# Where a gathering engine rests: a pause behind every row gather, or a long one behind every six

## The chip, the cores and the metric

One core of one Trainium2 chip runs the whole program. The metric is the device time of one execution in microseconds (us); before the change it is 2441.01 us, the median of 3 runs (2437.29 to 2442.39). Engine names in the profile: PE is TensorE, DVE VectorE, ACT ScalarE, POOL GpSimd, SP SyncE.

## The reference

A graph of 6250 nodes with 128 features each and 106,250 edges (sorted by target node). It runs three graph convolutions and one message network. Cut to what is computed:

```python
h = relu(layernorm(x))                                    # 6250 x 128
def sage(h, l):                                           # three of these
    agg = segment_sum(h[src], dst) / max(degree, 1)
    return agg @ W_l[l].T + b_l[l] + h @ W_r[l].T
h1 = relu(sage(h, 1)); h2 = relu(sage(h1, 2)) + h1
x  = x + sage(h2, 3)
h  = relu(layernorm(x))
msg = silu(concat(h[src], edge_attr) @ mw1 + mb1)         # one message per edge
agg = segment_sum(msg, dst)
x  = x + h + silu(concat(h, agg) @ uw1 + ub1) @ uw2 + ub2
```

## The kernel before

The node table of each layer lies in HBM (`table[l]`, one row per node), and the loop variable `l` counts four stages: `l` = 0, 1 and 2 are the three convolutions, `l` = 3 is the message network. The features and the accumulator `acc` stay in SBUF, transposed, for all nodes.

A stage has to add, for every edge, the row of its source node to its target node. Edges stand 128 to a tile, and three tiles (`BT = 3`) are a block, so there are 277 blocks (`NB`). For a block GpSimd issues three indirect DMAs (L772, `gath<-table,src_sb`), each fetching the 128 rows that one tile's edges name. TensorE then multiplies each gathered tile by a one-hot matrix that VectorE made (L1459), which sums the rows by target node into a window of 31 nodes (`sum_block`, L1005, in the first stage L1008 and L1012), and VectorE adds the window to `acc` (L1469).

In the first three stages only part of the edges goes this way: the others are summed as a dense product with counts of edges between nodes (`dense_step`, L1055 and L1063; the counts are made in the first stage, L1024 and L1027). So stage 0 gathers 117 blocks, stages 1 and 2 gather 77 each, and stage 3 all 277: 351, 231, 231 and 831 indirect DMAs, 1644 in all. In stage 3 the gathered row is added to the product of the edge features (L1085) by VectorE (`add_features`, L1553), ScalarE takes the silu of it (L943), and only then comes `sum_block`.

GpSimd's queue is the loop at L762 to L777, the same for all four stages. Before a block's first gather it waits until the block seven earlier has given its buffer back (`LAPS = 7`: `block_summed` of TensorE in stages 0 to 2, `pre_ready` of VectorE in stage 3). Then, for each of the three tiles, it issues the gather and behind it a memset of the small tile `early_rest`, whose semaphore `early_rested` the next memset waits for. Nobody else reads `early_rest`; `EARLY_REST` is its width, 2 elements of bf16. TensorE, VectorE and ScalarE work through lists that are written out in program order: on TensorE, `ticks(l)` says ahead of which dense step a block's sums stand, so a late gather holds up everything behind it on TensorE. A stage's end (averages, the products with the weights, the next table) begins when all its blocks and dense steps are added.

Of the kernel before, what the change touches and what calls it, by code (L numbers as in the profile page):

```python
# [24 lines left out]
F32 = mybir.dt.float32  # L25
# [9 lines left out]
P = 128  # L35
# [12 lines left out]
BT = 3  # L48
# [49 lines left out]
BLOCKS_BEFORE = [sum(BLOCKS[:l]) for l in range(5)]  # L98
# [63 lines left out]

EARLY = 3
LAPS = 7
EARLY_REST = 2
DIRECT = 2
SPREAD = [(2, 4), (4, 8), (8, 13)]
assert SPREAD[0][0] == DIRECT and SPREAD[-1][1] == NCH
# [47 lines left out]
def slot(l, n):  # L216

    g = BLOCKS_BEFORE[l] + n
    return g % LAPS, g // LAPS


def after(eng, sem, value):

    if value > 0:
        eng.wait_ge(sem, value)


def staggered(*stages):

    for at in range(NCH + max(lag for lag, _ in stages)):
        for lag, stage in stages:
            if 0 <= at - lag < NCH:
                c = at - lag
                stage(c, c % 2, JC if c < NCH - 1 else JL)


def gnn_kernel(nc, x, src_t, dst_t, dst_first, tile_first, edge_T, WlT, bl, WrT, mw1, mb1, uw1, ub1, uw2, ub2, out):
    with ExitStack() as ctx:  # L240
        def sb(name, shape, dt=F32):
            return ctx.enter_context(nc.sbuf_tensor(name, shape, dt))

        def sem(name):
            return ctx.enter_context(nc.semaphore(name))
# [12 lines left out]
        def place(size):  # L258

            placed.append(placed[-1] + -(-size // 32) * 32)  # L260
            return placed[-2]

        region_at = place(2 * (PIECES + PAIRS + LOWS + DEGS))
        parts_at = place(2 * NTILE * 3 * D)
# [8 lines left out]
        def over(name, shape, dt, at):  # L273

            return nc.alloc_sbuf_tensor_at(name, shape, dt, offset=at)
# [35 lines left out]
        assert halves_at + 4 * NTILE * 2 * D <= gath_at  # L311


        gath_all = over("gath", [P, LAPS * BT * 3 * D], BF16, gath_at)
        gath_parts = gath_all[:, :].rearrange("p (t m) -> p t m", t=LAPS * BT)
        gath = gath_all[:, 0:LAPS * BT * 2 * D].bitcast(F32).rearrange("p (t d) -> p t d", t=LAPS * BT)
# [68 lines left out]
        flag_ready = sem("flag_ready")  # L385
        gathered = [sem(f"gathered{s}") for s in range(LAPS)]
        onehot_ready = sem("onehot_ready")
        early_rest = sb("early_rest", [P, EARLY_REST], BF16)
        early_rested = sem("early_rested")
        block_summed = sem("block_summed")  # L390
# [41 lines left out]
        def apart(eng):  # L432

            eng.sem_inc(passed, 1)

        def cols(c, n):
            return slice(c * CH, c * CH + n * P)
# [20 lines left out]
        def new_rows(c, q, n):  # L458

            return (rows if c % ROWS < 2 else xin)[:, c % 2, 0:n]  # L460

        def written(l, q):

            return 16 * len(range(q, NCH, len(table_in[l]))) * (1 if l == 3 else l + 1)
# [213 lines left out]
        @block.gpsimd  # L678
        def _(pool):
            nc.gpsimd.memset(ident[:, :], 0.0).then_inc(const_built, 1)  # L680
            nc.gpsimd.memset(ones, 1.0).then_inc(const_built, 1)
            nc.gpsimd.memset(ones_h[:, :], 1.0)
            nc.gpsimd.memset(eps_col[:, :], EPS).then_inc(const_built, 1)
            nc.gpsimd.iota(iota_i, pattern=[[1, KS]], base=0, channel_multiplier=0).then_inc(const_built, 1)
            pool.wait_ge(const_built, 4)
            nc.gpsimd.affine_select(out=ident[:, :], in_=ident[:, :], compare_op=ALU.not_equal, fill=1.0, base=0,
                                    pattern=[[-1, P]], channel_multiplier=1).then_inc(const_built, 1)

            def first_rest(s, of, to):

                def stage(c, q, n):
                    pool.wait_ge(s["part0_ready"], c + 1)
                    after(pool, s["parts_ready"], c - 1)
                    after(pool, s["part1_ready"], c - 1)
                    nc.gpsimd.tensor_tensor(to[:, q, 0:n], of(c, q, n), parts[:, c * JC:c * JC + n, 0, :], ALU.subtract).then_inc(s["rest_ready"], 1)
                return stage

            def third_part(s, of):

                def stage(c, q, n):  # L700
                    pool.wait_ge(s["part1_ready"], c + 1)
                    nc.gpsimd.tensor_tensor(parts[:, c * JC:c * JC + n, 2, :], of[:, q, 0:n], parts[:, c * JC:c * JC + n, 1, :],
                                            ALU.subtract).then_inc(s["parts_ready"], 1)
                return stage

            def low_half(s):

                def stage(c, q, n):
                    pool.wait_ge(s["high_ready"], c + 1)
                    nc.gpsimd.tensor_tensor(halves[:, c * JC:c * JC + n, 1, :], new_rows(c, q, n), hn[:, q, 0:n], ALU.subtract).then_inc(s["half1_ready"], 1)  # L710
                return stage

            def zero(s):

                def stage(c, q, n):
                    pool.wait_ge(s["z_mm"], c + 1)
                    end = NA if c == NCH - 1 else (c + 1) * CH
                    nc.gpsimd.memset(acc[:, 0, c * CH:end], 0.0).then_inc(acc_zeroed, 1)
                return stage

            def at_least_one(c, q, n):

                if c == 0:
                    pool.wait_ge(st[1]["sums_done"], 1)
                to = acc[:, 1, cols(c, n)]
                nc.gpsimd.tensor_scalar(to, to, 1.0, None, ALU.max).then_inc(st[1]["degree_ready"], 1)

            def left_edges(l):

                pool.wait_ge(flag_ready, 1)  # L730
                n_left = pool.value_load(left_flag[0:1, 0:1], min_val=0, max_val=EP)
                with pool.If(n_left > 0):
                    s = lf[l]
                    with pool.Fori(0, NT) as t:
                        pool.wait_ge(s["idx"], 16 * t + 16)
                        apart(pool)
                        pool.indirect_dma_start(
                            out=gath_left if l > 0 else gath_left_parts, out_offset=None, in_=table[l],
                            in_offset=bass.IndirectOffsetOnAxis(ap=idx_left[:, 0:1].bitcast(U32), axis=0),
                        ).then_inc(s["gathered"], 16)  # L740

            nc.gpsimd.memset(shared[:, :].bitcast(F32), 0.0).then_inc(starts_ready, 1)
            nc.gpsimd.memset(acc[:, 0, :], 0.0).then_inc(acc_zeroed, NCH)
            pool.wait_ge(edges_in, 64)
            for l in range(4):
                if l == 0:
                    staggered((1, third_part(st[0], rest_rows)), (0, first_rest(st[0], kept_rows, rest_rows)))
                    pool.wait_ge(st[0]["parts_ready"], NCH)
                    pool.wait_ge(st[0]["turned"], NCH)
                    nc.gpsimd.memset(acc[:, 1, :], 0.0).then_inc(degree_zeroed, 1)  # L750
                elif l == 1:
                    for c in range(DIRECT):
                        at_least_one(c, c % 2, JC)
                    staggered((3, low_half(st[1])), (0, zero(st[1])))
                elif l == 2:
                    staggered((3, low_half(st[2])), (0, zero(st[2])))

                for q, done in enumerate(table_in[l]):
                    pool.wait_ge(done, written(l, q))
                if l > 1:  # L760
                    left_edges(l)
                for n in range(BLOCKS[l]):  # L762
                    place, _ = slot(l, n)

                    if l == 3:
                        after(pool, pre_ready, n - LAPS + 1)
                    else:
                        after(pool, block_summed, BLOCKS_BEFORE[l] + n - LAPS + 1)
                    apart(pool)
                    for j in range(BT):  # L770
                        t = BT * (FIRST[l] + n) + j
                        pool.indirect_dma_start(  # L772
                            out=(gath if l > 0 else gath_parts)[:, BT * place + j, :], out_offset=None, in_=table[l],
                            in_offset=bass.IndirectOffsetOnAxis(ap=src_sb[:, t:t + 1].bitcast(U32), axis=0),
                        ).then_inc(gathered[place], 16)
                        after(pool, early_rested, BT * (BLOCKS_BEFORE[l] + n) + j)
                        nc.gpsimd.memset(early_rest[:, :], 0.0).then_inc(early_rested, 1)  # L777
                if l < 2:
                    left_edges(l)

# [993 lines left out]
```

## Time and profile before

| | |
|---|---|
| median of the runs | 2441.01 us |
| the profiled execution's own time | 2437.29 us |
| its span in the trace | 2435.5 us |
| PE busy | 1983.3 us (81%) |
| POOL busy | 1901.2 us (78%) |
| ACT busy | 1107.7 us (45%) |
| DVE busy | 1073.5 us (44%) |
| chain that ended last: POOL | 47% |
| chain that ended last: PE | 20% |
| chain that ended last: issue | 11% |

The page cuts the span into 40 slices. Busy shares say how full an engine is; what sets the end is read from the chain of work that ended last, which is followed back from the last instruction to whatever released each step. "issue" in it is time in which an engine waited for nothing that the profile shows. A gather's span on POOL is the time in which GpSimd makes the transfer's descriptors, not the transfer itself.

### The profile page before, as it was taken

To read this page: it belongs to the slowest core of one execution; us is meant where nothing else is said; L and a number is where in the kernel's file an instruction comes from. 1 tells how busy PE (TensorE), PEld (TensorE's weight loads), DVE (VectorE), ACT (ScalarE), POOL (GpSimd) and SP (SyncE) were. 2 spreads that over 40 slices of the span, in tenths; PEclk is the share of its full clock that TensorE was granted. 3 is DMA by queue.
4 is the path that set the end of the run, shared out by engine and by line. 5 is a ranking of instruction groups with operands and counts; after the bars stand their busy time and mean duration, and the time that the engine had idled before them with its cause. 6 is when DMAs were issued, how large, how long until landed. Compare 5 with 4: busy or idle time off the path is not lost.

```text
span 2435.5 us, 39997 instructions
## 1 busy us (share of the span) xinstructions
PE 1983.3 (81%) x10734; PEld 1513.3 (62%) x10734; DVE 1073.5 (44%) x3131; ACT 1107.7 (45%) x2015; POOL 1901.2 (78%) x3381
## 2 busy tenths in 40 slices
PE   1589999999699998999999677777777778777776
PEld 0244555444387876687777466666676677766675
DVE  8877878776433333644444322222222222222222
ACT  4776777666487775776677221111111111111111
POOL 4488888887588885888864388888888888888886
PEclk9889999999899999999999765555555555555555
DMA  4389989887598786687776333333333333333331
GB/s 120 115 294 307 302 296 312 294 285 261 187 286 266 250 257 202 190 265 232 246 223 212 112 101 103 113 110 110 104 110 108 105 108 109 109 110 105 113 102 50
DMA packets 262395, 443.74 MB, mean 182 GB/s; under 512 B 34709, under 2 KB 211032, under 8 KB 255512
## 3 DMA queue, kind: packets, MB, share of 16 engines
q1 hardware_dynamic: 196744, 259.07, 34.7%
q0 software_dynamic: 58224, 119.35, 16.6%
q10 hardware_dynamic: 7200, 62.72, 6.5%
q8 instruction: 91, 1.49, 0.3%
q14 instruction: 136, 1.11, 0.1%
HBM read 360.58 MB, written 80.42 MB: 181 GB/s over the span
## 4 chain that ended last, share of the span: by engine, by line
POOL 47%; PE 20%; issue 11%; DVE 4%; DMA 2%; ACT 1%; DVEq 1%; POOLq 0%; ACTq 0%
POOL gath L772 42%; PE bank L1055 9%; POOL early_rest L777 5%; PE bank L1005 3%; PE bank L1063 2%; DMA gath<-table,src_sb 1%; PE bank L1024 1%; PE bank L1085 1%; DVE msg L1553 1%; PE bank L1100 1%; PE bank L1127 1%; PE bank L1237 1%; ACT shared L897 1%; PE bank L1101 0%; DVE acc L1713 0%
## 5 line engine op out<-in xcount | busy, mean ns | idle before, releaser
L772 POOL DMA_INDIRECT gath<-table,src_sb x1644 | 1606.1, 977 | 389.3 <-issue 350.4
L1005 PE MATMUL bank<-onehot,msg 128*128 128x31 f32 x1662 | 381.2, 383 | 259.6 <-DVE onehot L1459 152.1
L1005 PEld LDWEIGHTS bank<-onehot,msg 128*128 128x128 f32 x1662 | 355.7, 310 | 327.2 <-ACT msg L943 322.5
L943 ACT ACTIVATE msg<-msg 128x384 f32<-128x384 f32 x277 | 144.7, 522 | 891.5 <-DVE msg L1553 891.5
L1055 PE MATMUL bank<-unit,halves 128*128 128x500 f32 x1960 | 511.1, 408 | 17.8 <-ACT unit L517 12.6
L517 ACT CAST unit<-region 128x500 fp32r<-128x500 f16 x840 | 454.1, 606 | 104.0 <-PE bank L1055 101.2
L1553 DVE TENSOR_TENSOR msg<-bank,gath 128x384 f32<-128x384 f32 x277 | 154.5, 558 | 698.5 <-issue 361.4
L860 ACT CAST shared<-bank 128x490 f32 x600 | 373.6, 623 | 144.3 <-PE bank L1027 111.1
L1085 PE MATMUL bank<-mw,region 128*128 128x128 f32 x1662 | 422.0, 423 | 0.8 <-DVE shared L1600 0.8
L1055 PEld LDWEIGHTS bank<-unit,halves 128*128 128x128 f32 x1960 | 363.4, 194 | 92.5 <-ACT unit L517 21.8
L1085 PEld LDWEIGHTS bank<-mw,region 128*128 128x128 f32 x1662 | 366.1, 316 | 12.4 <-issue 10.9
L1063 PE MATMUL bank<-region,parts 128*128 128x500 f16 x1176 | 318.2, 378 | 9.4 <-DVE dense_sum L1480 9.4
L1469 DVE TENSOR_TENSOR acc<-acc,bank 128x31 f32 (+1 forms) x548 | 106.3, 194 | 382.5 <-PE bank L1005 248.0
L1024 PE MATMUL bank<-region 128*128 128x490 bf16 x600 | 220.7, 396 | 20.2 <-DVE region L1514 12.2
L1514 DVE TENSOR_SCALAR region<-iota_h,key 128x540 bf16<-128x540 f16 x600 | 218.1, 399 | 29.2 <-PE bank L1027 25.9
L777 POOL MEMSET early_rest<- 128x2 bf16 x1644 | 201.9, 123 | 0.7
L1005 PEld LDWEIGHTS bank<-onehot,gath 128*128 128x128 f32 x924 | 125.5, 192 | 34.3 <-issue 24.5
L1063 PEld LDWEIGHTS bank<-region,parts 128*128 128x128 bf16 x1176 | 90.8, 100 | 89.7 <-issue 11.5
L1459 DVE TENSOR_TENSOR onehot<-iota_f,rel 128x93 f32<-128x93 f32 x548 | 138.7, 255 | 1.3 <-issue 1.2
L1027 PE MATMUL bank<-region 128*128 128x49 bf16 x599 | 128.8, 215 | 0.0
L1005 PE MATMUL bank<-onehot,gath 128*128 128x31 f32 x924 | 117.2, 263 | 14.2 <-DMA gath<-table,src_sb 14.0
L1024 PEld LDWEIGHTS bank<-region 128*128 128x128 bf16 x600 | 59.5, 99 | 106.0 <-DVE region L1514 28.3
(149 smaller groups left out, 1365.2 us busy)
## 6 DMA issues: line engine op xcount, KB each, us to landing
region<-counts SPq DMA_DIRECT2D x196, 875.0 KB
counts<-shared ACTq DMA_DIRECT2D x50, 1225.0 KB
region<-in_edge_T SPq DMA_DIRECT2D x138, 384.0 KB, 3.2
gath<-table,src_sb POOLq DMA_INDIRECT x1644
table<-shared SPq DMA_DIRECT2D x36, 256.0 KB, 2.3
table<-parts SPq DMA_DIRECT2D x12, 384.0 KB, 2.6
acc<-in_x SPq DMA_DIRECT2D x12, 256.0 KB, 5.3
shared<-in_x SPq DMA_DIRECT2D x12, 256.0 KB
```

The source lines that it names most:

```text
L517: copy(units[h][:, :].rearrange("p (b n) -> p b n", b=RG), ring[:, q, :, h * G:(h + 1) * G]).then_inc(done, 1)
L772: pool.indirect_dma_start(out=(gath if l > 0 else gath_parts)[:, BT * place + j, :], out_offset=None, in_=table[l], in_offset=bass.Indirec ...
L777: nc.gpsimd.memset(early_rest[:, :], 0.0).then_inc(early_rested, 1)
L860: counted = nc.scalar.copy(stage[:, g % 2, :, bass.ds(at, CW)], count_bank(t))
L943: nc.scalar.activation(msg[:, n % NMSG], msg[:, n % NMSG], ACT.Silu).then_inc(msg_ready, 1)
L1005: mm = nc.tensor.matmul(summed_in(l, n)[:, 0:W], of, onehot[:, n % HOTS, j, :], start=(j == 0), stop=(j == BT - 1))
L1024: mm = nc.tensor.matmul(count_bank(t), low_of(t), pairhot[:, t % NPAIR, 0:KW].rearrange("p (h w) -> p h w", h=NTILE), start=True, stop=(t ...
L1055: mm = nc.tensor.matmul(sum_bank(ordinal), halves[:, hi, a, :], units[h][:, :], start=(hi == 0 and a == 0), stop=(hi == NTILE - 1 and a == 1))
L1063: mm = nc.tensor.matmul(sum_bank(ordinal)[:, 0:g * G].rearrange("p (b n) -> p b n", b=g), parts[:, hi, a, :], ring[:, q, 0:g, h * G:(h + 1 ...
L1085: mm = nc.tensor.matmul(edge_bank(n)[:, j * D:(j + 1) * D], efT[:, h % NEF, t * P:(t + 1) * P], mw[:, 1, :], start=True, stop=True)
L1514: nc.vector.tensor_scalar(pairhot[:, t % NPAIR, :], iota_h[:, :], key[:, t:t + 1], None, ALU.is_equal).then_inc(pairhot_ready, 1)
L1553: nc.vector.tensor_tensor(msg[:, n % NMSG].rearrange("p t d -> p (t d)"), edge_bank(n)[:, 0:BT * D], gath[:, BT * place:BT * (place + 1), ...
```

## The change

The memset behind every gather stays only in stages 0 to 2, and its tile is 128 elements of bf16 wide, not 2. In stage 3 the gathers stand behind each other without one; there, ahead of every second block but the first (n = 2, 4, ..., 276), stands one memset of a tile of 1024 elements of fp32, laid over the place of `parts` (which only stage 0 uses).

```diff
-EARLY_REST = 2
+BURST, REST = 2, 1024
+EARLY_REST = 128
...
+        rest = over("rest", [P, REST], F32, parts_at)
...
+        rested = sem("rested")
...
                     if l == 3:
                         after(pool, pre_ready, n - LAPS + 1)
+                        if n % BURST == 0 and n > 0:
+                            if n > BURST:
+                                pool.wait_ge(rested, n // BURST - 1)
+                            nc.gpsimd.memset(rest[:, :], 0.0).then_inc(rested, 1)
                     else:
                         after(pool, block_summed, BLOCKS_BEFORE[l] + n - LAPS + 1)
                     apart(pool)
...
                         ).then_inc(gathered[place], 16)
-                        after(pool, early_rested, BT * (BLOCKS_BEFORE[l] + n) + j)
-                        nc.gpsimd.memset(early_rest[:, :], 0.0).then_inc(early_rested, 1)
+                        if l < 3:
+                            after(pool, early_rested, BT * (BLOCKS_BEFORE[l] + n) + j)
+                            nc.gpsimd.memset(early_rest[:, :], 0.0).then_inc(early_rested, 1)
```

The order on GpSimd in stage 3, before the change, over a little more than one block (`pre_ready` is VectorE's count of finished feature additions):

```order
L772 DMA gath<-table,src_sb 128x128 [waits pre_ready]
L777 MEMSET early_rest 128x2 [waits early_rested]
L772 DMA gath<-table,src_sb 128x128
L777 MEMSET early_rest 128x2 [waits early_rested]
L772 DMA gath<-table,src_sb 128x128
L777 MEMSET early_rest 128x2 [waits early_rested]
L772 DMA gath<-table,src_sb 128x128 [waits pre_ready]
```

And with the change, over two pairs of blocks on the same engine in the same stage (L779 is the gather, L773 the new memset; "x3" is three in a row):

```order
L779 DMA gath<-table,src_sb 128x128 x3
L779 DMA gath<-table,src_sb 128x128 [waits pre_ready]
L779 DMA gath<-table,src_sb 128x128 x2
L773 MEMSET rest 128x1024 [waits rested,pre_ready]
L779 DMA gath<-table,src_sb 128x128 x3
L779 DMA gath<-table,src_sb 128x128 [waits pre_ready]
L779 DMA gath<-table,src_sb 128x128 x2
```

Six gathers now stand in a row (a wait on `pre_ready` is still among them), and the wait for the buffer of an even block is carried by the memset ahead of it. All in all 831 small memsets go and 138 large ones come.

In stage 1 GpSimd's order before the change is

```order
L772 DMA gath<-table,src_sb 128x128 [waits block_summed]
L777 MEMSET early_rest 128x2 [waits early_rested]
L772 DMA gath<-table,src_sb 128x128
L777 MEMSET early_rest 128x2 [waits early_rested]
L772 DMA gath<-table,src_sb 128x128
```

and with the change

```order
L779 DMA gath<-table,src_sb 128x128 [waits block_summed]
L785 MEMSET early_rest 128x128 [waits early_rested]
L779 DMA gath<-table,src_sb 128x128
L785 MEMSET early_rest 128x128 [waits early_rested]
L779 DMA gath<-table,src_sb 128x128
```

Only the memset's width differs; the same holds for stages 0 and 2, and no other engine's list is changed.

## Rows read from the trace of the kernel before

**Rows 1.** The page: the chain that ended last, share of the span by line.
```profile
POOL gath L772 42%; PE bank L1055 9%; POOL early_rest L777 5%; PE bank L1005 3%; PE bank L1063 2%; DMA gath<-table,src_sb 1%; PE bank L1024 1%; PE bank L1085 1%; DVE msg L1553 1%; PE bank L1100 1%; PE bank L1127 1%; PE bank L1237 1%; ACT shared L897 1%; PE bank L1101 0%; DVE acc L1713 0%
```
**Rows 2.** Four gathering stretches: PE, PEld, DVE, ACT, POOL busy; clock, DMA share, GB/s.
```profile
115.00:597.00 482.00, 451.81 (x3715) 231.39 (x3716) 380.31 (x1080) 343.13 (x551) 420.21 (x703) 0.97 0.89 297
661.00:953.00 292.00, 276.96 (x1406) 233.08 (x1407) 93.50 (x311) 222.25 (x411) 246.50 (x462) 0.98 0.83 261
1005.00:1314.00 309.00, 293.87 (x1497) 241.02 (x1496) 130.09 (x424) 228.78 (x442) 249.03 (x462) 0.97 0.80 251
1377.00:2422.00 1045.00, 788.19 (x3441) 709.20 (x3439) 266.01 (x848) 157.44 (x300) 885.05 (x1662) 0.55 0.37 105
```
**Rows 3.** The same stretches, the gathers (L772) alone: POOL busy.
```profile
115.00:597.00 482.00, 372.64 (x351) 0.97 0.89 297
661.00:953.00 292.00, 220.19 (x231) 0.98 0.83 261
...
1377.00:2422.00 1045.00, 790.50 (x831) 0.55 0.37 105
```
**Rows 4.** The same stretches, the small memsets (L777) alone, stages 0 and 3.
```profile
115.00:597.00 482.00, 48.41 (x351) 0.97 0.89 297
...
1377.00:2422.00 1045.00, 98.70 (x831) 0.55 0.37 105
```
**Rows 5.** The chain that ended last within 420:480, 661:953, 1005:1314 and 1377:2422.
```profile
by line: POOL gath L772 79.0%; issue 11.7%; POOL early_rest L777 9.7%; POOLq L434 0.4%
...
by line: POOL gath L772 64.6%; issue 12.5%; PE bank L1055 12.0%; POOL early_rest L777 7.7%; PE bank L1005 1.6%; DMA gath<-table,src_sb 1.2%; POOLq L434 0.4%; DVE onehot L1459 0.4%; DVE unit L517 0.2%; POOLq L731 0.1%
...
by line: PE bank L1055 58.3%; PE bank L1005 11.4%; issue 4.7%; ACT shared L897 2.8%; PE bank L1100 2.5%; PE bank L1127 2.4%; PE bank L1101 2.2%; DVEq L1486 2.0%; DVE acc L1495 1.6%; ACT unit L517 1.5%; DVE unit L517 1.2%; PE bank L1118 1.2%
...
by line: POOL gath L772 67.6%; issue 16.0%; POOL early_rest L777 8.1%; PE bank L1085 2.1%; PE bank L1005 2.1%; DMA gath<-table,src_sb 1.8%; DVE msg L1553 1.3%; POOLq L434 0.4%; PE bank L1178 0.4%; ACT msg L943 0.3%; POOLq L240 0.0%; DVEq L2
```
**Rows 6.** What ended L772's idle time: stages 0 and 2 (us, times).
```profile
  PE bank L1012: 2.7, 5
...
  PE bank L1005: 15.6, 11
```
**Rows 7.** Timeline, a stretch of stage 3 (start us, us, what).
```profile
1903.79 0.95 POOL L772 DMA_INDIRECT gath<-table,src_sb  x1 [0.19 <-issue]
1904.73 0.12 POOL L777 MEMSET early_rest<- 128x2 bf16 x1
...
1905.05 0.95 POOL L772 DMA_INDIRECT gath<-table,src_sb  x1 [0.19 <-issue]
```
**Rows 8.** Timeline of POOL at the start.
```profile
0.29 0.10 POOL L1768 MEMSET const-float32-1.0<- 128x1 f32 x1
0.32 0.10 POOL L1768 MEMSET const-bfloat16-1.0<- 128x1 bf16 x1
...
1.03 0.20 POOL L682 MEMSET ones_h<- 128x128 bf16 x1
1.17 0.10 POOL L683 MEMSET eps_col<- 128x1 f32 x1
```
**Rows 9.** Timeline of POOL, the first gather of stage 0.
```profile
110.01 5.45 POOL L750 MEMSET acc<- 128x6372 f32 x1
115.63 1.23 POOL L772 DMA_INDIRECT gath<-table,src_sb  x1 [0.17 <-issue]
```
**Rows 10.** Groups of POOL by shape: busy us, mean ns, idle before.
```profile
L742 POOL MEMSET shared<- 128x4900 f32 x1 | 4.2, 4181 | 0.0
```
**Rows 11.** Timeline, the last sums of stages 0, 1 (its gather too) and 2.
```profile
601.56 0.40 PE L1008 MATMUL bank<-onehot,gath 128*128 128x31 bf16 x9
...
951.08 0.95 POOL L772 DMA_INDIRECT gath<-table,src_sb  x1 [0.19 <-issue]
...
954.73 0.83 PE L1005 MATMUL bank<-onehot,gath 128*128 128x31 f32 x6 [0.60 <-DMA gath<-table,src_sb]
...
1337.04 0.75 PE L1005 MATMUL bank<-onehot,gath 128*128 128x31 f32 x6
```

## The prediction

> **What bounds the kernel now.** I read the chain that ended last first. A reader should see that no line comes near the gathers of GpSimd, 42% of the span, and that the tiny memsets behind them hold another 5% [rows 1]. Then I asked the same view stage by stage, since a share over the whole span mixes stages with different limits [rows 5]. In the later part of stage 0 (420 to 480 us), all through stage 1 and all through stage 3, the chain runs from gather to memset to gather: POOL is the clock. In stage 3 gathers, memsets and "issue" make 92% of the stretch. In stage 2 the chain is TensorE's (L1055, 58%). Busy shares alone would have misled: in stages 0 and 1 PE is busier than POOL (452 of 482 us, 277 of 292) [rows 2], yet a late gather sets when it may go on.
>
> The period of GpSimd's loop comes next. One gather takes 0.95 us, the memset starts as it ends and takes 0.12, and the next gather starts 0.19 later, 1.255 us from start to start [rows 7]. The sum over stage 3 agrees: 790.5 us of gathers and 98.7 of memsets in 1045.0 us leave 155.8 idle, 0.19 for each of 831 [rows 2 to 4].
>
> **Stages 0 to 2, a wider memset.** One instruction per gather stays one instruction; its width goes from 2 to 128 elements. The trace has a bf16 memset of 128 elements, 0.20 us, beside 0.10 for one element [rows 8], and the small one is 0.12 in the loop [rows 7]. I take +0.086 us for each. Its upper bound is +0.11: start to start, memsets of 128 elements are 0.14 apart, those of one 0.03 [rows 8]. Its lower bound is nothing, if the 0.19 idle behind it were a preparation of the gather that goes on beside the memset. Against that stands the gather behind a memset of 5.45 us: it still starts 0.17 after it [rows 9], so a longer memset hides at most 0.02 of it.
> Stage 0: 351 x 0.086 = 30 us. POOL waited for buffers there for only 2.7 us in all [rows 6], which absorbs as much. At the stage's end TensorE sums the last block at 601.6 us, 4.9 behind the last gather's end (596.7, the end of the stretch), and 2.7 of that is the transfer's landing, as stage 1 shows below: 2.2 us are slack [rows 2, 11]. 30 - 2.7 - 2.2 = 25 us.
> Stage 1: 231 x 0.086 = 20 us, all on the path: the last gather ends at 952.03, and its sums at 954.73 had waited for its landing, 2.7 us [rows 11].
> Stage 2: the same 20 us more on POOL, but TensorE sums the last block at 1337 us, 23 us behind the last gather (the stretch ends with it at 1314) [rows 2, 11], and POOL sits 15.6 us waiting for TensorE [rows 6]. The dense steps cover it: 0.
> Together +45 us; bounds 0 and 0.11 x 582 = +64.
>
> **Stage 3, no memset behind a gather.** Everything hangs on one duration that the trace does not show: the idle time g between two gathers with nothing between them. 831 memsets (98.7 us) and their gaps (155.8) go, 254.5 us. Back come 138 gaps behind the long memsets, the memsets themselves, and 693 gaps g.
> A memset of 1024 fp32 elements: from 1 element at 0.10 us [rows 8] and 4900 at 4.181 [rows 10] the slope is 0.83 ns an element, so 0.95 us. With a gap of 0.19 behind it, 138 x 1.14 = 157 us.
> For g the ends are 0 (the gather is already queued and starts at once, as the memset does) and 0.31, the distance that the memset fills now: that removing it wins nothing. The nearest rows are the gaps ahead of a gather, 0.17 and 0.19 behind a memset of 5.45 us or 0.12 us alike [rows 7, 9]. As the gap does not depend on what went before, I take it for the gather's own start. It is somewhat more than it looks, because a memset's row ends after the engine is free: two rows of 0.10 us start 0.03 apart [rows 8], so some 0.06 of each row lies beside the next instruction. A gather has no such tail, as the memset starts right at its end. So g = 0.19 + 0.05 = 0.24 us, and 693 x 0.24 = 166 us.
> Sum for stage 3: 157 + 166 - 254.5 = +69 us. With g = 0.19 it is +34, with 0.31 +117, with 0 it is -97. Stage 3 gets longer though five memsets in six are gone, because a small memset costs 0.05 to 0.12 us a gather, and the one long pause costs 1.14 for six, 0.19 each.
> No other engine takes over: PE has 788 / 277 = 2.85 us of work for a block [rows 2] against 3.8 us of POOL, at a granted clock of 0.55, and POOL's seven buffers even out bursts of six gathers. The wait on `rested` is for a memset that ended six gathers before. Behind the long memset on POOL only gathers are queued, and those who wait for them are VectorE (L1553), then ScalarE and TensorE, in stage 3's own pace.
>
> The trace puts 0.17 to 0.19 us between a predecessor and a gather, but 0.03 us between the starts of two small memsets [rows 7 to 9]. [...]
>
> **Sum.** The profiled execution took 2437.3 us, 2435.5 of it span. 2437.3 + 45 + 69 = 2551. It is the fastest of the three runs, 3.7 below their median, so I predict 2555 us.
>
> **Rivals.**
> Gathers queue without a gap (faster). If g is near 0, six gathers take 5.7 us and the long memset 1.14, a pair of blocks 6.85 against 7.53 now. Stage 3 gets 97 us shorter, 3.4 us a block, still above PE's 2.85; with the 45 us of the early stages 2437 + 45 - 97 = 2385. For it: a memset starts right at a gather's end [rows 7]. Against it: the same 0.17 to 0.19 us behind two predecessors of very different length. It decides from g under (254.5 - 157 - 45) / 693 = 0.075 us.
> Bursts make the gathers themselves longer. In stage 3 a gather is 790.5 / 831 = 0.951 us, in stage 0 it is 372.64 / 351 = 1.062, with the DMA engines 0.89 busy rather than 0.37 [rows 2, 3]. If gathers at 1.19 us from start to start run into something of that kind, the 693 that follow another directly pay 0.11 each, +77: 2551 + 77 = 2628. For it: nowhere does the trace show two gathers without a pause. Against it: in stage 1 the DMA engines are 0.83 busy and a gather is 220.19 / 231 = 0.953 us [rows 2, 3], so load alone does not do it.
> A page of the Trainium skill bears on this (Perfetto Trace Analysis, section "DMA Instruction — SWDGE (GPSIMD)"): a gather's span ends when the last descriptor is written, and the transfer may begin before that if there are more descriptors than the buffer takes. By it a full buffer would show as a longer gather; no gather of stage 3 is long enough to show one.
> The wider memset is hidden. If stage 0's TensorE, busy 452 of 482 us, is the real clock there, the 25 us go: 2551 - 25 = 2526. For it: the chain before 419 us is not POOL's. Against it: 79% of the chain in 420 to 480 us is L772 [rows 5].
> Nothing changes to speak of: g between 0.07 and 0.08, all else as above: 2441.
>
> **How the numbers follow.** What I forecast (g from 0.15 to 0.31, the early stages 35 to 64 us) I give 0.64; its own range is 2480 to 2620. Longer gathers 0.15; gathers without a gap 0.11; stage 0 hidden 0.08; nothing 0.02. Runs of this kernel spread 0.2%, so within 0.2% counts as no change, and it spans g from 0.07 to 0.08. Faster 0.11, same 0.02, slower 0.87. The range of 8 in 10 leaves out the cases without a gap and without a change, and the worst of longer gathers: 2480 to 2635.
>
> **What would show it.** Stage 3's stretch, first to last gather, near 1114 us and not 1045; the gap ahead of a gather that follows a gather, 0.24 us (the forecast stands from 0.15); L773 at 0.95 us x138; L785 at 0.20 us x813; gathers still 0.95 in stage 3; stage 1 some 20 us longer from first to last gather; stage 2's chain still L1055. I am wrong on the sign if that gap is under 0.075 us, on the size if the gathers of stage 3 average above 1.0.

## The result and the profile after

The kernel with the change takes 2594.57 us (median of 4 runs, 2591.16 to 2599.47) beside 2441.7 us before (4 runs): 1.0635 times as long, 95% interval 1.0616 to 1.0654. Three further runs of it lie at 2597.05 to 2599.84 us. The forecast was 2555 us with a range of 2480 to 2635. The direction and the range held; the loss is 153 us where 114 were forecast.

The page after, the chain that ended last by engine and by line:

```profile
POOL 54%; issue 18%; PE 16%; DVE 7%; DMA 2%; ACT 2%; DVEq 1%; POOLq 0%; ACTq 0%
POOL gath L779 44%; PE bank L1063 6%; POOL rest L773 5%; POOL early_rest L785 5%; PE bank L1071 2%; PE bank L1013 2%; DMA gath<-table,src_sb 2%; PE bank L1032 1%; DVE region L1522 1%; PE bank L1093 1%; DMA table<-shared 1%; ACT shared L868 0%; PE bank L1108 0%; DVE msg L1561 0%; ACT shared L905 0%
```

Beside [rows 1] the gathers are still first (L779 is the old L772), and the two memsets now hold 5% each. "issue", time on the chain in which an engine waits for nothing that the profile shows, went from 11% to 18%. That is the larger surprise: 831 memsets went, and the stage table below shows that what grew is POOL doing nothing.

The same stretches as [rows 2], each from its first gather to its last, and the gathers of each alone as in [rows 3] (us of the stretch, then busy us):

```profile
115.00:623.00 508.00, 459.28 (x3707) 232.76 (x3708) 384.16 (x1075) 342.10 (x549) 449.74 (x703) 0.96 0.85 282
690.00:999.00 309.00, 280.55 (x1401) 230.23 (x1402) 92.53 (x309) 220.82 (x407) 270.59 (x462) 0.98 0.79 245
1052.00:1367.00 315.00, 296.54 (x1501) 241.43 (x1500) 131.71 (x427) 228.51 (x442) 273.59 (x462) 0.97 0.80 249
1426.00:2580.00 1154.00, 817.45 (x3438) 723.32 (x3436) 264.94 (x848) 157.23 (x300) 918.91 (x969) 0.54 0.34 96
...
115.00:623.00 508.00, 366.88 (x351) 0.96 0.85 282
690.00:999.00 309.00, 220.25 (x231) 0.98 0.79 245
...
1426.00:2580.00 1154.00, 785.62 (x831) 0.54 0.34 96
```

Stage 0 is 26 us longer (508 against 482), stage 1 17 (309 against 292), stage 2 6 (315 against 309), stage 3 109 (1154 against 1045). They add to 158, the difference of the two spans, 2593.6 and 2435.5. The windows are cut at whole microseconds, so each difference is good to about 1 us; by the starts of its first and last gather stage 1 grew by 18 (661.8 to 951.1 before, 690.3 to 998.0 after). In stage 3 POOL has 918.9 us of work, 34 more than before, in a stretch 109 longer: two thirds of this stage's loss, 75 of 109 us, is idle time between gathers.

Stage 3 in POOL's timeline (start us, us, what, idle before it), which answers to [rows 7]:

```profile
1949.86 0.98 POOL L773 MEMSET rest<- 128x1024 f32 x1
1951.00 0.95 POOL L779 DMA_INDIRECT gath<-table,src_sb  x1 [0.17 <-POOL rest L773]
1952.25 0.95 POOL L779 DMA_INDIRECT gath<-table,src_sb  x1 [0.30 <-issue]
1953.51 0.94 POOL L779 DMA_INDIRECT gath<-table,src_sb  x1 [0.30 <-issue]
1954.76 0.95 POOL L779 DMA_INDIRECT gath<-table,src_sb  x1 [0.30 <-issue]
1956.01 0.94 POOL L779 DMA_INDIRECT gath<-table,src_sb  x1 [0.30 <-issue]
1957.26 0.94 POOL L779 DMA_INDIRECT gath<-table,src_sb  x1 [0.30 <-issue]
1958.19 0.98 POOL L773 MEMSET rest<- 128x1024 f32 x1
```

This is the row that no trace of before could show: behind a gather the next one starts 0.30 us later, behind a memset 0.17 us later. Before the change a memset of 0.12 and a gap of 0.19 filled the same 0.31 us [rows 7]. From start to start a gather costs 1.25 us with the small memset and 1.25 us without it. What was removed had cost nothing; what was added costs all but 0.3 us of its 1.13.

### The profile page after: what moved, and what is told of

Its sections match the earlier page's. It is cut to its first block, busy times and chain, and to the rows that moved or that the text cites. A ratio compares the mean times of both kernels' runs of the same rounds, so it can differ in the third digit from the quotient of the medians.

```text
span 2593.6 us, 39439 instructions
## 1 busy us (share of the span) xinstructions
PE 2026.8 (78%) x10734; PEld 1525.8 (59%) x10734; DVE 1077.9 (42%) x3131; ACT 1107.4 (43%) x2015; POOL 2013.4 (78%) x2688
## 4 chain that ended last, share of the span: by engine, by line
POOL 54%; issue 18%; PE 16%; DVE 7%; DMA 2%; ACT 2%; DVEq 1%; POOLq 0%; ACTq 0%
POOL gath L779 44%; PE bank L1063 6%; POOL rest L773 5%; POOL early_rest L785 5%; PE bank L1071 2%; PE bank L1013 2%; DMA gath<-table,src_sb 2%; PE bank L1032 1%; DVE region L1522 1%; PE bank L1093 1%; DMA table<-shared 1%; ACT shared L868 0%; PE bank L1108 0%; DVE msg L1561 0%; ACT shared L905 0%
## 5 line engine op out<-in xcount | busy, mean ns | idle before, releaser
L779 POOL DMA_INDIRECT gath<-table,src_sb x1644 | 1595.9, 971 | 432.4 <-issue 401.0
L1013 PE MATMUL bank<-onehot,msg 128*128 128x31 f32 x1662 | 394.4, 391 | 339.5 <-DVE onehot L1467 194.1
L1013 PEld LDWEIGHTS bank<-onehot,msg 128*128 128x128 f32 x1662 | 361.5, 314 | 422.3 <-ACT msg L951 421.5
L1063 PE MATMUL bank<-unit,halves 128*128 128x500 f32 x1960 | 509.6, 407 | 17.4 <-ACT unit L520 12.3
L1063 PEld LDWEIGHTS bank<-unit,halves 128*128 128x128 f32 x1960 | 362.0, 194 | 92.2 <-ACT unit L520 21.5
L1071 PE MATMUL bank<-region,parts 128*128 128x500 f16 x1176 | 323.7, 383 | 9.5 <-DVE dense_sum L1488 9.5
L1522 DVE TENSOR_SCALAR region<-iota_h,key 128x540 bf16<-128x540 f16 x600 | 223.5, 407 | 36.3 <-PE bank L1035 33.4
L785 POOL MEMSET early_rest<- 128x128 bf16 x813 | 185.5, 228 | 0.4
L773 POOL MEMSET rest<- 128x1024 f32 x138 | 133.9, 970 | 0.1
```

What stands on the lines that cost most here:

```text
L773: nc.gpsimd.memset(rest[:, :], 0.0).then_inc(rested, 1)
L779: pool.indirect_dma_start(out=(gath if l > 0 else gath_parts)[:, BT * place + j, :], out_offset=None, in_=table[l], in_offset=bass.Indirec ...
L1013: mm = nc.tensor.matmul(summed_in(l, n)[:, 0:W], of, onehot[:, n % HOTS, j, :], start=(j == 0), stop=(j == BT - 1))
L1063: mm = nc.tensor.matmul(sum_bank(ordinal), halves[:, hi, a, :], units[h][:, :], start=(hi == 0 and a == 0), stop=(hi == NTILE - 1 and a == 1))
L1071: mm = nc.tensor.matmul(sum_bank(ordinal)[:, 0:g * G].rearrange("p (b n) -> p b n", b=g), parts[:, hi, a, :], ring[:, q, 0:g, h * G:(h + 1 ...
L1522: nc.vector.tensor_scalar(pairhot[:, t % NPAIR, :], iota_h[:, :], key[:, t:t + 1], None, ALU.is_equal).then_inc(pairhot_ready, 1)
```

## The experiments

**The two halves of the change, each alone.** The theory after the result, A below: between two gathers POOL is idle for 0.305 us anyway, and a memset lies inside that or sticks out of it. First, stage 3 as changed and the early stages as before:

```diff
-EARLY_REST = 128
+EARLY_REST = 2
```

> The change in stage 3 alone: six gathers in a row and one 1024-element memset ahead of every second block; stages 0 to 2 keep the 2-element memset behind each gather. Theory A (a gather starts 0.305 us after the one before it whether or not a small memset stands between, so a small memset costs nothing and the long one costs its 0.97 + 0.17 - 0.305 = 0.83 us): stage 3 grows by 138 x 0.83 = 115 us less about 4 from gathers at 0.945, so about +110 us, 2552 us in all. Rival B (half of the loss comes in the early stages or through an interplay, because the shifted stages change what runs beside what): +80 us or less here, the rest only with both parts together.

Measured: 2549.99 us (ratio to before 1.0465, 1.0448 to 1.0483), 111 us over the 2438.6 of before beside it. Then the other half, in the kernel before:

```diff
-EARLY_REST = 2
+EARLY_REST = 128
...
-                        nc.gpsimd.memset(early_rest[:, :], 0.0).then_inc(early_rested, 1)
+                        nc.gpsimd.memset(early_rest[:, 0:(EARLY_REST if l < 3 else 2)], 0.0).then_inc(early_rested, 1)
```

> The change in stages 0 to 2 alone: memsets of 128 elements there, 2-element memsets behind each gather in stage 3 as before the change. Theory A: the period of the gathers grows by 0.08 us in each stage; stage 0 pays 25, stage 1 18, stage 2 about 3, so +48 us, 2490 us. Rival B: with stage 3 as before, under +30 us.

Measured: 2486.75 us (1.0202, 1.0181 to 1.0224), +48 us. The halves add to 159 us. The whole is 153 by the medians and 158 by the spans of the two profiled executions, so an interplay of the halves is worth 6 us at the most: B falls both times. The timeline of the second in stage 1 shows the period, 1.335 us:

```profile
800.04 0.95 POOL L772 DMA_INDIRECT gath<-table,src_sb  x1 [0.17 <-issue]
800.99 0.22 POOL L777 MEMSET early_rest<- 128x128 bf16 x1
801.37 0.95 POOL L772 DMA_INDIRECT gath<-table,src_sb  x1 [0.17 <-issue]
```

**No memset at all.** One of my rivals was that gathers in long rows get longer. The loop without any memset, in any stage:

```diff
-                        after(pool, early_rested, BT * (BLOCKS_BEFORE[l] + n) + j)
-                        nc.gpsimd.memset(early_rest[:, :], 0.0).then_inc(early_rested, 1)
```

> No memset behind any gather in any stage, 1644 gathers in a row but for the waits for buffers. Theory A: the small memset lay wholly inside the 0.305 us gap, so the gap ahead of each gather stays 0.305 and the time stays within 0.5%; as gathers behind a gather take 0.945 us and not 0.951, 831 x 0.006 = 5 us in stage 3 and some 3 in stages 0 and 1 could be won: 2433 us. Rival C (gathers in long rows fill something up, the descriptors' place or the queue, and need a pause now and then, which six in a row are too few to show): gathers well over 1.0 us or gaps over 0.4 us, and a time above 2450 us.

Measured: 2428.04 us, ratio 0.9963 (0.9947 to 0.9979). Its timeline in stage 3:

```profile
1900.18 0.94 POOL L772 DMA_INDIRECT gath<-table,src_sb  x1 [0.30 <-issue]
1901.43 0.94 POOL L772 DMA_INDIRECT gath<-table,src_sb  x1 [0.30 <-issue]
1902.68 0.94 POOL L772 DMA_INDIRECT gath<-table,src_sb  x1 [0.30 <-issue]
```

and its group of gathers (busy us, mean ns, idle before):

```profile
L772 POOL DMA_INDIRECT gath<-table,src_sb x1644 | 1598.9, 973 | 579.6 <-issue 540.0 <-PE bank L1003 23.3 <-PE bank L1010 8.7
```

Neither the gather (0.973 us in the mean of all 1644) nor the gap grew: no rest is needed in this kernel, C falls. This version is also the fastest of all, 0.4% under the kernel before, a small difference but outside its interval, and about 6% under the kernel with the change. Some 6 of the 10 us stand in stage 3, whose gathers are done in 1038 us rather than 1045, since a gather that follows a gather takes 0.944 us rather than 0.950; the rest was not traced.

**Is it the pause's length, or that it stands there?** Stage 3 as changed, but the memset ahead of every second block 2 elements wide:

```diff
-BURST, REST = 2, 1024
-EARLY_REST = 128
+BURST, REST = 2, 2
+EARLY_REST = 2
```

> Stage 3 as in the change, but its memset ahead of every second block is 2 elements wide, not 1024; stages 0 to 2 as before the change. Theory A: the price of the pause is its length alone; 138 memsets of 0.12 us fit into the 0.305 us gap, so the time is that without memsets in stage 3, about 2437 us (within 0.3% of before). Rival D (what costs is that the memset ahead of a block now carries the waits, for its own predecessor and for the buffer, and holds the gathers behind it): most of the 110 us stays, over 2500 us.

Measured: 2435.17 us (0.9982, 0.9971 to 0.9993). D falls: the same instructions with the same waits are free if they are short. Then 256 elements in the same place:

```diff
-BURST, REST = 2, 2
+BURST, REST = 2, 256
```

> As the run with a pause of 2 elements ahead of every second block, but 256 elements wide. Theory A (the gap between two gathers is the larger of 0.305 us and the memset's own time plus 0.17): a memset of 0.31 us gives a gap of 0.48, 0.175 more than free, 138 times: +24 us over that run's 2435, 2459 us, stage 3 at 1063 us from first to last gather. Rival E (a long pause costs its whole length, the gap behind it being added to the usual 0.305): +43 us or more, 2478 us.

Measured: 2460.59 us (1.0088, 1.0058 to 1.0119), 25 us over the run with 2 elements. Its timeline:

```profile
1901.60 0.94 POOL L779 DMA_INDIRECT gath<-table,src_sb  x1 [0.30 <-issue]
1902.54 0.33 POOL L773 MEMSET rest<- 128x256 f32 x1
1903.04 0.95 POOL L779 DMA_INDIRECT gath<-table,src_sb  x1 [0.17 <-POOL rest L773]
1904.29 0.94 POOL L779 DMA_INDIRECT gath<-table,src_sb  x1 [0.30 <-issue]
```

From the end of a gather to the next one's start that is 1903.04 - 1902.54 = 0.50 us in these rows and 0.49 in the mean of all 138, and (0.49 - 0.305) x 138 = 26 us. So the gap behind a memset takes the place of the 0.30 and is not added to it: E (+43) falls.

**Where does a memset begin to cost?** The kernel before with another width behind every gather, in all stages:

```diff
-EARLY_REST = 2
+EARLY_REST = 32
```

> The kernel before the change with memsets of 32 elements and not 2 behind every gather of every stage. Theory A: 0.03 us longer memsets at the most, 0.13 + 0.18 = 0.31 us, still the size of the gap: the time stays within 0.5% of before, at the most +8 us. Rival F (each element costs, 0.83 ns x 30 for 1644 gathers less those of stage 2): +35 us, 2474 us.

Measured: 2437.37 us (0.9997, 0.9980 to 1.0013), no change; F, a price for each element, falls.

```profile
1900.95 0.14 POOL L777 MEMSET early_rest<- 128x32 bf16 x1
1901.26 0.95 POOL L772 DMA_INDIRECT gath<-table,src_sb  x1 [0.17 <-issue]
```

And with 64:

```diff
-EARLY_REST = 2
+EARLY_REST = 64
```

> The same with 64 elements. Theory A: memset 0.15 us, gap 0.33, period 1.28 against 1.255: 1413 gathers of stages 0, 1 and 3 at 0.025 to 0.03 us each, less some 4 us of slack in stage 0: +31 to +38 us, 2473 us. Rival F: 62 x 0.83 ns x 1413 = +73 us, 2511 us.

Measured: 2463.65 us (1.0104, 1.0063 to 1.0144), +25 us, six less than the least that A gave. The step that A had to show is there: 30 elements more cost nothing, the next 32 cost 25 us. Stage 3 pays 21 of them, as A had it: its gathers start from 1381.7 to 2445.1 us, before from 1377.6 to 2419.9. What is missing is most of the 10 us of stages 0 and 1: stage 3 begins only 4 us later than before, and in the three runs above with the early stages of before it began 2 to 3 later. Where the early stages got their part back was not traced.

```profile
1899.21 0.95 POOL L772 DMA_INDIRECT gath<-table,src_sb  x1 [0.16 <-issue]
1900.16 0.17 POOL L777 MEMSET early_rest<- 128x64 bf16 x1
1900.48 0.95 POOL L772 DMA_INDIRECT gath<-table,src_sb  x1 [0.16 <-issue]
```

The timelines of all seven runs follow one rule. Where no buffer is waited for, the next gather starts 0.305 us behind the end of the last one, or 0.16 to 0.17 us behind the memset between them, whichever is later. In us, with the memset's time and the gap from the end of a gather to the start of the next, all from stage 3 but for 128 elements (stage 1); the memsets are bf16 where nothing else stands:

| memset between | its time | time + 0.165 | gap seen |
|---|---|---|---|
| none | 0 | | 0.305 |
| 2 | 0.12 | 0.28 | 0.305 |
| 32 | 0.14 | 0.31 | 0.305 |
| 64 | 0.17 | 0.33 | 0.33 |
| 128 | 0.22 | 0.385 | 0.385 |
| 256 (fp32) | 0.33 | 0.495 | 0.49 |
| 1024 (fp32) | 0.97 | 1.135 | 1.13 |

Why a gather keeps the next one off for 0.30 us and a memset for 0.17 was not settled. The wait for a buffer is not the cause: the gap is 0.30 us inside a block and ahead of a block's first gather alike (the six gathers in a row above hold both). The trace shows that a memset starts right at a gather's recorded end. The Trainium skill (Perfetto Trace Analysis, section "DMA Instruction — SWDGE (GPSIMD)") has a gather's row end when the last descriptor is written, and the core that wrote it come to the end of its program later. If the 0.14 us by which 0.305 exceeds 0.165 are that end, which is an estimate from the rows here, then a memset must be able to begin beside it and a gather not. That is a guess; no run here tells it from another cause.

## Why the prediction came out as it did

**The bound.** Right: POOL's loop sets stage 3, stage 1 and the later part of stage 0. The chain of the kernel after in stages 1, 2 and 3, beside [rows 5]:

```profile
by line: POOL gath L779 60.1%; POOL early_rest L785 13.8%; PE bank L1063 13.0%; issue 10.1%; PE bank L1013 1.9%; DMA gath<-table,src_sb 1.4%; POOLq L437 0.4%; DVE unit L520 0.2%; DVE onehot L1467 0.2%; POOLq L734 0.0%
...
by line: PE bank L1063 31.0%; POOL gath L779 27.0%; issue 8.8%; PE bank L1013 6.6%; POOL early_rest L785 6.2%; ACT shared L905 2.3%; PE bank L1108 2.1%; ACT unit L520 1.9%; DMA gath<-table,src_sb 1.8%; PE bank L1109 1.8%; PE bank L1135 1.5%
...
by line: POOL gath L779 54.5%; issue 28.6%; POOL rest L773 10.3%; PE bank L1013 1.8%; PE bank L1093 1.8%; DVE msg L1561 0.9%; DMA gath<-table,src_sb 0.7%; PE bank L1179 0.5%; PE bank L1186 0.3%; ACT msg L951 0.2%; POOLq L437 0.2%; POOLq L77
```

**The wider memset, forecast +45 us, measured +48 alone.** The forecast of +0.086 us a gather has no working (the rows named give 0.20 - 0.12 = 0.08). It was 0.08 in stage 1 (1.335 against 1.255), from two errors that nearly cancel: the memset is 0.22 us and not 0.20 in the loop, and the gap behind it is 0.17 and not 0.19. Stage 1 was to pay 20 and grew by 17 to 18. Stage 0's stretch was to grow by 27 (30 less POOL's waits), with 2 us of slack at its end to take off. It grew by 26, but this sum was luck in part. The memsets of stage 0 alone, after, beside [rows 4]:

```profile
115.00:623.00 508.00, 83.47 (x351) 0.96 0.85 282
```

They took 35 us more, not 30; the gathers became 6 us shorter (366.9 against 372.6), for which the sum had no term, and the idle time 3 us shorter. The slack was not used: TensorE summed the last block 6 us behind the stretch's end (629.05 against 623), where it had been 4.9.

**Stage 2, forecast 0 and "the chain stays L1055".** Partly wrong. The dense steps are still first (L1063, 31%), but POOL took 27% of the chain where it had had too little to be listed. POOL's waits for buffers fell from 15.6 us [rows 6] to 3.2:

```profile
L779 POOL DMA_INDIRECT gath<-table,src_sb x231: 949/951/1388, 1052.2 to 1365.3; - x116
...
  PE bank L1013: 3.2, 3
```

The cover that I named was used up, and it cost little, though not nothing: stage 2's stretch is 6 us longer, and the start of stage 3's gathers moved by only 49 us in all (1377.6 to 1426.4), 26 + 17 of which come from stages 0 and 1. The second run, with stage 3 as before, has the same shares in stage 2 (L1055 30%, POOL's gathers 27%).

**Stage 3, forecast +69 us, measured +109.** The long memsets were sized well: 138 x 1.14 = 157 us forecast, 138 x 1.13 = 156 by the trace. The gathers became 5 us shorter in the sum (785.6 against 790.5), which I had not seen. The term that failed is g. I took the gap ahead of a gather as the gather's own start, independent of what went before, and so 0.19 + 0.05 = 0.24 us; it is 0.305, and 693 x 0.065 = 45 us are missing. 69 + 45 - 5 = 109, to the microsecond or so that the windows allow. The evidence I leaned on, the same gap behind a memset of 0.12 and one of 5.45 us, was two rows of the same kind: the instruction just ahead was a memset in both. And they are not the same. The 0.02 us by which they differ, which I read as what a longer memset can hide, was the floor showing through: behind the 0.12 us memset the gather was held until 0.305 us after the last gather (0.19 behind the memset), and behind the long one only the memset's own 0.17 was left. The upper bound that I had written down, 0.31, "that removing it wins nothing", was the truth.

**The rivals.** Gathers without a gap: wrong by the whole of 0.3 us. Longer gathers in a burst: 0.944 us, shorter if anything, and still so with 1644 of them in a row. The wider memset hidden in stage 0: refuted by its stretch, 508 us against 482, and by the second run, where the wide memsets alone cost 48 us.

## What to carry to other kernels

Removing an instruction gives back only what sticks out of the gap that it stands in. Before pricing a removal by the instruction's busy time plus the idle time behind it, ask what the gap would be without it, and look for a row with the same neighbour in front, not only the same one behind. If no trace has such a row, as here, take the upper bound seriously, since one run that leaves the instruction out settles it. And a pause on the engine that sets the time has to be shown to be needed: here the kernel was fastest with none, by 0.4%.

## What was new about the hardware

In no run here did an indirect gather of 128 rows follow another on GpSimd sooner than 1.24 us from start to start (mostly 0.944 us and a gap of 0.305), and a memset of 2 or of 32 bf16 elements for each partition between them was free. A gather behind a memset takes 0.950 us, one behind a gather 0.944. A memset in this loop takes 0.12 us (2 elements), 0.14 (32), 0.17 (64) and 0.22 (128) in bf16, 0.33 (256) and 0.97 (1024) in fp32. The next gather starts 0.16 to 0.17 us behind one that is long enough.
